# The shared-expert stage forms its own normalised rows and tiles 192 as 128 + 64, the experts scale their rows by the gate weights, the text is loaded later

**Profiler page.** One profiled execution on the slowest core, in us unless ns is written; L12 is line 12 of the kernel. 1 busy time (PEld: TensorE's weight loads), 2 busy tenths in 40 slices (PEclk: granted clock), 3 DMA queues, 4 the chain that ended last, 5 costly groups with the idle time before them and its releaser, 6 DMA issues. The chain is left out here.

```text
span 1810.7 us, 52146 instructions
## 1 busy us (share of the span) xinstructions
PE 1658.0 (92%) x17620; PEld 1543.0 (85%) x17620; DVE 1410.2 (78%) x4208; ACT 1024.3 (57%) x1941; POOL 976.5 (54%) x1295
## 2 busy tenths in 40 slices
PE   4899999968999999999999999749999999969998
PEld 4799999967888888888888888549999999958887
DVE  2678888756888888888888888658888888838888
ACT  2335443337777777777777777324554555525554
POOL 1378777753565665556566555536666666631110
PEclk8999999989999999999999999669999999969999
DMA  7777777741233222222222222257777777759996
GB/s 161 238 246 287 252 248 215 219 121 30 83 103 92 83 84 84 84 82 86 82 83 84 84 83 78 72 159 218 220 217 219 220 217 222 215 167 291 293 294 222
DMA packets 168685, 295.86 MB, mean 163 GB/s; under 512 B 39917, under 2 KB 119194, under 8 KB 168396
## 3 DMA queue, kind: packets, MB, share of 16 engines
q1 hardware_dynamic: 134892, 217.90, 41.1%
q0 software_dynamic: 27584, 63.82, 11.1%
q10 hardware_dynamic: 6048, 12.00, 1.8%
HBM read 194.46 MB, written 99.16 MB: 162 GB/s over the span
## 5 line engine op out<-in xcount | busy, mean ns | idle before, releaser
L141 PE MATMUL emb_ps<-w_tok_parts,pat_high 121*128 121x384 f32 x1176 | 346.0, 367 | 36.9 <-DVE pat_low L173 31.3
L1011 POOL DMA_INDIRECT y_rows_dram<-y_x,dest_i x244 | 235.0, 963 | 169.2 <-DVE y_x L1082 127.8
L525 POOL DMA_INDIRECT slots_dram<-x,posi x256 | 255.2, 997 | 131.6 <-issue 131.6
L143 PE MATMUL emb_ps<-w_tok_parts,pat_low 121*128 121x192 f32 x1176 | 298.2, 254 | 0.0
L232 ACT ACTIVATE pat_high<-pat 121x1536 fp32r<-121x1536 f32 x98 | 145.8, 1488 | 215.1 <-DMA pat<-patches 209.0
L141 PEld LDWEIGHTS emb_ps<-w_tok_parts,pat_high 121*128 121x128 f32 x1176 | 225.5, 192 | 41.0 <-issue 26.1
L143 PEld LDWEIGHTS emb_ps<-w_tok_parts,pat_low 121*128 121x128 f32 x1176 | 229.4, 195 | 0.0
L173 DVE TENSOR_TENSOR pat_low<-pat,pat_high 121x1536 fp32r<-121x1536 f32 x98 | 172.3, 1758 | 47.2 <-ACT pat_high L232 44.1
L1071 PE MATMUL yp_x<-w_x,hT_x 96*128 96x192 f32 x976 | 178.5, 326 | 0.1
L1113 ACT ACTIVATE xT_high_x<-tp_x 96x512 fp32r<-96x512 f32 x122 | 72.6, 595 | 168.2 <-PE tp_x L1052 165.8
L204 POOL TENSOR_TENSOR vare_one<-mv_one,eps 128x1 f32<-128x1 f32 x98 | 102.2, 1043 | 109.9 <-DVE mv_one L167 109.9
(11 more groups left out here) (223 smaller groups left out, 4639.7 us busy)
## 6 DMA issues: line engine op xcount, KB each, us to landing
pat<-patches SPq DMA_DIRECT2D x98, 726.0 KB
w_x<-w_experts SPq DMA_DIRECT2D x122, 288.0 KB
x_x<-slots_dram SPq DMA_DIRECT2D x122, 194.0 KB, 2.6
y_c<-y_rows_dram SPq DMA_DIRECT2D x38, 576.0 KB, 6.7
h_sb<-seq_dram SPq DMA_DIRECT2D x64, 194.0 KB, 2.5
x_c<-x_dram POOLq DMA_DIRECT2D x38, 288.0 KB, 6.1
hs_c<-h_dram SPq DMA_DIRECT2D x38, 288.0 KB, 4.3
out_dram<-hs_c ACTq DMA_DIRECT2D x38, 288.0 KB, 4.0
```

The lines of the kernel that those rows point to most:

```text
L141: pe.matmul(ps[i][:, :, :].rearrange("p a c -> p (a c)"), high[i][:, t, :], w_parts[:, t, :, :].rearrange("p a c -> p (a c)"), start=(t == ...
L143: last = pe.matmul(ps[i][:, 0, :], low[i][:, t, :], w_parts[:, t, 0, :], start=False, stop=(t == kt - 1))
L525: pool.indirect_dma_start(slots, bass.IndirectOffsetOnAxis(ap=posi[i % 2][:, n, t:t + 1], axis=0), x2[i][:, t, 0:ROW], None).then_inc(sent ...
L1011: pool.indirect_dma_start(y_rows, bass.IndirectOffsetOnAxis(ap=dest_i[c % R][:, n:n + 1], axis=0), y[c % R][:, n, :], None).then_inc(y_st[ ...
```

**Old kernel.**

- time, median of 3 runs: 1809.62 us (1808.68 to 1829.74)
- the profiled execution: 1812.32 us, its span 1810.7 us
- TensorE busy: 1658.0 us, 92%
- VectorE busy: 1410.2 us, 78%
- ScalarE busy: 1024.3 us, 57%
- GpSimd busy: 976.5 us, 54%
- DMA: 295.86 MB, 163 GB/s over the span
- experts' PSUM results to SBUF (VectorE, 128x384): 550 ns each
- gate-weighted additions of the last stage (VectorE, 128x192): 414 ns each, 6 a unit

**Computes.**

```python
def _mlp(x, wfc, wproj):
    h = jnp.square(jax.nn.relu(x @ wfc))
    return h @ wproj
shared = _mlp(x, w_fc_sh, w_proj_sh)
logits = xf.astype(jnp.float32) @ router_w.T
scores = jax.nn.sigmoid(logits)
_, idx = jax.lax.top_k(scores + balance_bias, K)
tw = jnp.take_along_axis(scores, idx, axis=-1)
tw = tw / (tw.sum(-1, keepdims=True) + 1e-20)
...
h = jnp.square(jax.nn.relu(jnp.einsum('nc,ech->neh', xf, w1)))
y = jnp.einsum('neh,ehc->nec', h, w2)
routed = jnp.einsum('nec,ne->nc', y, combine)
return shared + routed.reshape(Bx, Tx, Cx)
...
h = _L0_tok_ref(x, L0_tok_W)
h = jnp.concatenate([h, txt], axis=1)
h = h + _L0_attn_ref(_layernorm(h, axis=-1), ...)
h = h + _L0_ffn_ref(_layernorm(h, axis=-1), ...)
```

**Change tried.**

- Embedding: the text is loaded at the start of round three, and its rows are normalised after four rounds, which are all unrolled, in place of two. The two stores of each leading row become one with a repeated source.
- Attention: h's rows are stored with their mean and reciprocal deviation (194 columns); x is no longer stored in order of tokens. GpSimd divides the two gate weights by their sum, in four operations, and they travel with the row to the experts (196 columns, not 194).
- Experts: rings of six in place of four. VectorE picks the gate weight of the tile's expert in four small operations; ScalarE takes the result from PSUM, in two operations with the weight as scale, in place of VectorE's copy.
- Last stage: GpSimd forms x from h's rows. Channels are tiled 128 + 64 in place of 96 + 96; the remainder of the 64 is put below its rounded part in the same tile, so that the up product takes 10 matmuls in place of 12. VectorE squares the first 128 hidden channels by multiplying the relu with PSUM, ScalarE squares the other 64. The two routed rows and h are added without weights, the shared result last, into a tile of its own.

```diff
-    TXT_AT = 2 * RING - 2
+    UNROLLED = 4
...
-            for k in range(2):
+            for k in range(UNROLLED):
                 for i in range(RING):
...
+                        slot = 2 * (2 * c + j)
                         for gg in range(2):
-                            for t in range(2):
-                                sp.dma_start(by_group[gg, 2 * (2 * c + j) + t, :, :], emb[r][B * j:B * j + B, :])\
-                                  .then_inc(emb_out[r], 16)
+                            sp.dma_start(seq[:, 128 * gg + slot:128 * gg + slot + 2, :],
+                                         emb[r][B * j:B * j + B, :].rearrange("p (t c) -> p t c", t=1).to_broadcast([B, 2, SEQ]))\
+                              .then_inc(emb_out[r], 16)
...
-            for gg in range(2):
-                pool.dma_start(words[B * gg:B * gg + B, :, 0:CH], txt.rearrange("b (u g) c -> g b u c", g=2)[gg, :, :, :]).then_inc(words_in, 16)
+            def load_text():
+                for gg in range(2):
+                    pool.dma_start(words[B * gg:B * gg + B, :, 0:CH], txt.rearrange("b (u g) c -> g b u c", g=2)[gg, :, :, :]).then_inc(words_in, 16)
...
+                if isinstance(k, int) and k == 2 and i == 0:
+                    load_text()
...
-                    sp.wait_ge(h1_ready, s)
+                    sp.wait_ge(ln2_rstd, 2 * s)
...
-                if is_image(k, c - 3):
-                    sp.wait_ge(x2_ready, s - 2)
-                    sp.wait_ge(weight_ready, s - 2)
-                    store(x2_out[s - 3, :, :], x2[(c - 3) % 4], x2_st[(c - 3) % 4])
...
-                    wait(pool, x2_st[i], 48 * (k + (c - 1) // 4))
+                    h1_i = h1[(c - 1) % 2]
+                    rsqrt(s - 1, h1_i[:, :, CH:SEQ], vare2, h1_i[:, :, CH + 1], ln2_mv, ln2_rstd)
...
+                    gates = x2[i][:, :, ROW:FULL]
+                    pool.wait_ge(weight_ready, s - 3)
+                    pool.tensor_tensor(gate_sum[:, :], gates[:, :, 0], gates[:, :, 1], ALU.add).then_inc(gate, 1)
+                    pool.wait_ge(gate, 4 * (s - 4) + 1)
+                    pool.tensor_tensor(gate_sum[:, :], gate_sum[:, :], tiny[:, :], ALU.add).then_inc(gate, 1)
+                    pool.wait_ge(gate, 4 * (s - 4) + 2)
+                    pool.tensor_tensor(gate_sum[:, :], gate_sum[:, :], minus[:, :], ALU.pow).then_inc(gate, 1)
+                    pool.wait_ge(gate, 4 * (s - 4) + 3)
+                    pool.tensor_tensor(gates, gates, gate_sum[:, :].rearrange("p (j o) -> p j o", o=1).to_broadcast([128, J, 2]),
+                                       ALU.mult).then_inc(gate, 1)
+                    pool.wait_ge(gate, 4 * (s - 4) + 4)
                     pool.wait_ge(x2_ready, s - 3)
                     pool.wait_ge(pos_ready, s - 3)
                     pool.sem_inc(begun, 1)
                     for n in range(2):
                         for t in range(J):
                             pool.indirect_dma_start(slots, bass.IndirectOffsetOnAxis(ap=posi[i % 2][:, n, t:t + 1], axis=0),
-                                                    x2[i][:, t, 0:ROW], None).then_inc(sent[i], 16)
+                                                    x2[i][:, t, :], None).then_inc(sent[i], 16)
...
-    R, I = 4, SLOTS // 128
+    R, I = 6, SLOTS // 128
...
+                    r, of = (c + 2) % R, texp[:, bass.ds(t + 2, 1)]
+                    wait(dve, y_st[r], 16 * I * (k + (c + 2) // R))
+                    wait(dve, dest_ready, t + 2)
+                    for to, column, first, second in ((dest_i[r], CH, ALU.not_equal, ALU.add), (gate_1, ROW, ALU.is_equal, ALU.mult),
+                                                      (gate_2, ROW + 1, ALU.not_equal, ALU.mult)):
+                        last = dve.scalar_tensor_tensor(to[:, :], x[r][:, :, CH + 1], of, x[r][:, :, column], first, second)
+                    last.then_inc(gate_parts, 1)
+                    dve.wait_ge(gate_parts, t + 3)
+                    dve.tensor_tensor(gate[r][:, :], gate_1[:, :], gate_2[:, :], ALU.add).then_inc(dest_ready, 1)
...
+            def take(k, c):
+                act.wait_ge(dn_mm, R * k + c + 1)
+                act.wait_ge(dest_ready, R * k + c + 1)
+                wait(act, y_st[c % R], 16 * I * (k + c // R))
+                for n in range(I):
+                    last = act.activation(y[c % R][:, n, :], yp[c % 2][:, n, 0:CH], ACT.Copy, scale=gate[c % R][:, n:n + 1])
+                last.then_inc(y_ev, 1)
+
...
         @block.sync
         def _(sp):
-            sp.dma_start(wup[:, :, :], w_fc.rearrange("(k p) n -> p k n", p=KC)).then_inc(w_in, 16)
-            sp.dma_start(wdn[:, :, :], w_pr.rearrange("(k p) n -> p k n", p=KC)).then_inc(w_in, 16)
+            sp.dma_start(w[:, :, :], w_shared).then_inc(w_in, 16)
 
             def step(k, c):
                 u, i = 4 * k + c, c % 4
-                wait(sp, second, u - 3)
-                sp.dma_start(wt[i][:, :, :], rows_of(x2_rows, u, ROW, FULL)).then_inc(y_in[i], 16)
+                wait(sp, routed_added, u - 3)
+                sp.dma_start(hs[i][:, :, :], rows_of(h1_rows, u)).then_inc(hs_in[i], 16)
+                wait(sp, summed, u - 3)
                 sp.dma_start(y[i][:, :, :, :], y_rows[bass.ds(2 * UT * u, 2 * UT), :].rearrange("(p j n) c -> p j n c", j=J, n=2))\
                   .then_inc(y_in[i], 16)
-                wait(sp, out_st[i], 16 * (k + c // 4))
-                sp.dma_start(hs[i][:, :, :], rows_of(h1_rows, u)).then_inc(hs_in[i], 16)
             steps(sp, step)
 
         @block.gpsimd
         def _(pool):
             def step(k, c):
                 u, i = 4 * k + c, c % 4
-                wait(pool, x_tr, u - 3)
+                pool.wait_ge(hs_in[i], 16 * (k + c // 4) + 16)
+                wait(pool, x_tr, u - 1)
                 pool.sem_inc(units_begun, 1)
-                pool.dma_start(x[i][:, :, :], rows_of(x2_rows, u)).then_inc(x_in[i], 16)
+                for j in range(J):
+                    last = pool.tensor_scalar(x[c % 2][:, j, :], hs[i][:, j, 0:CH], hs[i][:, j, CH:CH + 1], hs[i][:, j, CH + 1:SEQ],
+                                              ALU.subtract, ALU.mult)
+                last.then_inc(x_ready, 1)
             steps(pool, step)
 
         @block.vector
         def _(dve):
             def split_x(k, c):
+                i = c % 2
                 dve.wait_ge(x_high, 4 * k + c + 1)
-                dve.tensor_tensor(xT_low[c % 2][:, :, :], tp[0:KC, :, 0:UT], xT_high[c % 2][:, :, :], ALU.subtract)\
-                   .then_inc(x_parts, 1)
+                dve.tensor_tensor(xT_low[i][:, :], tp[:, 0, 0:UT], xT_high[i][:, 0, :], ALU.subtract)
+                dve.tensor_tensor(xT_high[i][H:128, 1, :], tp[0:H, 1, 0:UT], xT_high[i][0:H, 1, :], ALU.subtract).then_inc(x_parts, 1)
+
+            def add_routed(k, c):
+                u, i = 4 * k + c, c % 4
+                dve.wait_ge(y_in[i], 16 * (k + c // 4) + 16)
+                dve.tensor_tensor(y[i][:, :, 0, :], y[i][:, :, 0, :], y[i][:, :, 1, :], ALU.add).then_inc(pair_added, 1)
+                dve.wait_ge(hs_in[i], 16 * (k + c // 4) + 16)
+                dve.wait_ge(x_ready, u + 1)
+                dve.wait_ge(pair_added, u + 1)
+                dve.tensor_tensor(y[i][:, :, 0, :], y[i][:, :, 0, :], hs[i][:, :, 0:CH], ALU.add).then_inc(routed_added, 1)
+
+            def add_shared(k, c):
+                u, i = 4 * k + c, c % 4
+                dve.wait_ge(dn_mm, u + 1)
+                dve.wait_ge(routed_added, u + 1)
+                wait(dve, out_st[i], 16 * (k + c // 4))
+                dve.tensor_tensor(res[i][:, :, :], yp[c % 2][:, 0:J, 0:CH], y[i][:, :, 0, :], ALU.add).then_inc(summed, 1)
 
             def step(k, c):
-                if not isinstance(k, int) or 4 * k + c + 1 < units:
+                u = 4 * k + c
+                if follows(k, c):
                     split_x(k, c + 1)
-                if not isinstance(k, int) or 4 * k + c >= 1:
-                    add(k, c - 1)
...
+                dve.wait_ge(relu_ev, u + 1)
+                wait(dve, dn_mm, u - 1)
+                dve.tensor_tensor(hT_a[c % 2][:, :], relu_a[:, :], hp[:, 0, 0:UT], ALU.mult).then_inc(sq_a, 1)
+                add_routed(k, c)
+                if not isinstance(k, int) or u >= 1:
+                    add_shared(k, c - 1)
+
+            dve.memset(tp[H:128, 1, :], 0.0).then_inc(tp_set, 1)
+            for i in range(2):
+                dve.memset(hT_b[i][H:128, :], 0.0).then_inc(tp_set, 1)
             dve.wait_ge(w_high_done, 1)
-            dve.tensor_tensor(w_low[:, :, :], wup[:, :, :], w_high[:, :, :], ALU.subtract).then_inc(w_parts, 1)
+            dve.tensor_tensor(w_low[:, 0, :], w[:, 0, :], w_high[:, 0, :], ALU.subtract).then_inc(w_parts, 1)
+            dve.tensor_tensor(w_low[0:H, 1, :], w[0:H, 1, :], w_high[0:H, 1, :], ALU.subtract).then_inc(w_parts, 1)
             split_x(0, 0)
             steps(dve, step)
-            add(*LAST)
+            add_shared(*LAST)
 
```

(140 more changed lines are left out.)

121 lines of the change are left out of this document (50 added, 71 removed).

**After the run.** Run time stayed within half a per cent, up by 0.5%.

The changed kernel takes 1817.74 us (median of 12 runs, 1809.68 to 1838.44), the kernel before 1809.4 us in the same sessions. The ratio is 1.005, 95% interval 1.0032 to 1.0067: slower by half a per cent, some 9 us. The profiled execution has a span of 1819.7 us, against 1810.7 us.

A forecast was written before the change was run, and what follows sets the result against it. The prediction took the last stage to be bound by TensorE, 98% busy, and as tightly by a loop across three engines. It summed 1810 + 10 (that loop) - 9 (start, tail, experts' ring) = 1811 us, range 1788 to 1832.

The forecast's parts named there:

- main step: Last stage: VectorE's square joins a loop across three engines, 5.04 to 5.3 us a unit, about +10 us over 38 units.
- Two up matmuls fewer of twelve: Last stage: ten of twelve up matmuls remain, 1.68 us for 2.01, so 0.33 us less a unit.
- The square and the second split operation: Last stage: squaring behind the next unit's split adds about 0.5 us, cutting the split in two some 0.1.
- x formed by GpSimd: Last stage: three operations of 1.01 us, 3.0 of 5.3 us a unit and two units ahead, so off the path.
- The case that was named for a faster outcome: Last stage: square slips in beside the split, stage runs at TensorE's pace, 4.3 us a unit, time near 1775 us.
- Four small operations per image on GpSimd in attention: Attention: they fit into the 2.2 us per image that GpSimd waits for mv.
- The text at the start: Start: text no longer shares DMA, where TensorE is busy only 31 of 60 us; -5 us.
- The tail: End of the last stage: the last unit's tail is one addition instead of a chain, -2 us.
- The experts' deeper rings: Experts' stage: the deeper ring saves perhaps 2 us.

**Why the prediction was right.**

The forecast was 1811 us, 0.1% slower, and 1817.74 us was measured, 0.5% slower. Its main step, a last stage that gets longer because VectorE's square enters a loop of three engines, was right; several smaller ones were not.

The main cause of the measured outcome is the place of VectorE's square in the last stage. In the kernel before, the copy of the transposed x (xT) out of PSUM and its split into a rounded part and a remainder ran under the down matmuls, and on the chain of work TensorE's matmuls lost 0.10 us a unit. In the changed one VectorE squares the first 128 hidden channels of a unit only after it has split the next unit's x, and the next up matmul needs the PSUM bank that the square reads. So TensorE waits for copy (0.82 us), two splits (0.56 and 0.55) and square (0.57), one after the other, and stands idle for 0.78 us in every unit. With 0.37 us less of up matmuls that makes 5.04 - 0.10 - 0.37 + 0.78 = 5.35 us a unit, and 5.36 us was measured. The forecast was 5.3 us and +10 us; the stage took 12.0 us more. Two kernels show that it is the square. With it moved ahead of the split, into VectorE's idle time, and nothing else altered, the last stage of the changed kernel fell from 211.4 to 196.6 us and the kernel took 1798.2 us, 0.6% faster than the kernel before (ratio 0.9943, 0.9912 to 0.9975). With it taken from ScalarE and put behind the split on VectorE in the kernel before, that kernel's last stage rose from 199.4 to 216.3 us and it took 1827.0 us, 0.9% slower.

The terms one by one:

- Two up matmuls fewer of twelve: 0.33 us a unit forecast, 0.37 measured (2.34 to 1.97 us on the chain). Right, and outweighed by the square.
- The square and the second split operation, +0.6 us a unit: right in kind. The two splits take 1.11 us for 0.95, the square 0.57 for "about 0.5", and the handover to TensorE 0.14.
- x formed by GpSimd, "off the path": right at 5.36 us a unit. GpSimd's three operations took 3.0 us, and no transpose waited for them but the first of the stage. Once the square was ahead of the split they did bind: about every third unit took 5.5 to 5.6 us, for a load of h of 5.1 us and GpSimd's 3.5 us.
- The case that was named for a faster outcome, a unit of 4.3 us and 1775 us in all "if the square slips in beside the split", was forecast too fast. It took off 0.39 us as TensorE's idle time; that was the idle time of the weight loads, and the matmuls had lost only 0.10 us. With the square ahead of the split a unit took 4.7 us where the loop of copy, split and up matmuls binds, more where x came late, and the whole kernel 1798 us.
- The first transposes of the last stage wait for a load of h and then for GpSimd, where they waited for one load of x: 17.3 us after the last matmul of the experts, not 13.7. These 3.6 us were left out of the sum.
- Four small operations per image on GpSimd in attention, which divide the gate weights by their sum and "fit into" its idle time: right for the loop, wrong for its end. While TensorE had images to work on they showed no cost. But the last four images pass through GpSimd one after the other, and with each it is 2.4 us from the first small operation to the first indirect DMA: the passage from attention to the experts took 49.4 us, not 42.0. Without the four operations it took 41.3 us, and the kernel 1809.7 us.
- The stores of x in attention: the forecast gave no term for dropping them. The change won 8.2 us in the attention loop (741.2 to 733.0). The kernel before without these stores and the waits that go with them took 1799.4 us (ratio 0.9958, 0.9933 to 0.9982), its attention loop 729.5 us. By which path the stores lengthen the loop is open.
- The text at the start, -5 us: the first matmul did start 5.0 us sooner. But the load only moved to round three, where one chunk of patches came 10.3 us late and TensorE was busy 29 of 40 us. With the text loaded first again TensorE was busy all 40, and the last embedding matmul started at 375.4 us, against 374.8 and 383.4 us in two kernels with the late load on the same chip; the kernel took 1810.0 us. Against the kernel before, the last embedding matmul came 3.3 us sooner, which is less than such starts differ from profile to profile. So no gain from the later load is shown, and whether it costs something is open.
- The tail, -2 us: 3.9 us measured, right in kind. The experts' deeper rings, -2: their stage took 390.1 us, not 389.2. TensorE had been busy 299.8 of 300 us there before, so there was no wait for a deeper ring to remove.

The terms that were left out came to +7.4 and +3.6 us on one side and -8.2 on the other, and nearly cancel. That is luck: the total is near the forecast partly for that reason.

**What to carry to other kernels.**

When an operation moves to a less busy engine, look at where it stands in that engine's order: VectorE had 1.4 us free just ahead of the split, and the same 0.56 us operation cost 0.65 us a unit behind it (5.36 us for 4.71) and nothing ahead of it. Work that hides in a steady loop is paid when the pipeline drains, for each item in flight: four small operations on GpSimd, for four images, 8.1 us here. A load that is moved away from the start lands somewhere else: here it landed where TensorE was waiting for loads of patches, and against the same kernel with the text first, the 4 us won at the start were gone by the end of the stage. And idle time of the weight loads is not idle time of TensorE: take what a loop can win from the matmuls' own waits.

**What the runs showed of the hardware.**

VectorE and GpSimd get in each other's way in the last stage. VectorE's addition of the two routed rows, both inputs in SBUF, takes 752 ns in the median and up to 1009, and GpSimd's operations that form x take 1008 ns and up to 1609; the addition of equal size with one input in PSUM stays at 743 to 758, also in the 7 of 38 units where it ran beside GpSimd's work. The first split, with one input in PSUM, is as steady: it took 557 or 558 ns in all units, and in 36 of 38 it ran beside GpSimd's operations. Lines of the changed kernel (ns minimum/median/maximum, first and last start in us):

```profile
L1238 DVE TENSOR_TENSOR y_c<-y_c x38: 751/752/1009, 1615.6 to 1812.9; 128x576 f32<-128x576 f32 x38
L1249 DVE TENSOR_TENSOR res_c<-yp_c,y_c x38: 743/752/758, 1624.0 to 1816.4; 128x576 f32<-128x576 f32 x38
L1222 POOL TENSOR_SCALAR x_c<-hs_c x114: 998/1008/1609, 1601.3 to 1803.9; 128x192 f32<-128x192 f32 x114
```

The long ones meet: in one unit of the changed kernel an addition of 0.92 us started at 1702.90 while GpSimd was at work (1700.73 to 1703.72), and the three operations that took 3.48 us, not 2.99, in the kernel with the square moved ahead of the split began at 1705.34, with an addition of 0.76 us at 1706.19. Taken singly, in the changed kernel, an addition that began 0.10 to 0.21 us after one of GpSimd's operations took 900 to 1009 ns and ended 0.10 us behind it, one that began 0.39 us or later into such an operation took 751 to 753 ns (but for one of 807), and an operation of GpSimd that began within 0.20 us after such an addition took 1436 to 1568 ns. The Trainium skill, page "SBUF — State Buffer", section "Who interferes with whom", says that a VectorE instruction with two SBUF inputs contends with a GpSimd instruction that reads SBUF, that one with at most one SBUF input does not, and that the order of issue decides which of the two waits. The traces agree on the first two points, and on the third for operations that begin close together: the additions that began 0.39 us or later came second and were not delayed. In the changed kernel no matmul waited for either of them once the stage was under way, so it cost nothing there.

Stores, with the waits that go with them, can lengthen a loop that moves little: with the stores of x the attention loop moved 86 GB/s, against 292 GB/s in the last stage, and without them and their waits it ran 11.7 us shorter. Whether it is the transfers or the waits was not tried.
